# Reordered loads and small work at the seams between the four stages of a hybrid layer

**Trace summary.** How to read it: one execution, slowest core, us unless ns; L and a number is a source line. 1 busy time by engine, 2 the same in 40 slices (tenths; PEclk the granted TensorE clock), 3 DMA queues, 4 the chain that set the end, 5 groups by cost and what they waited for, 6 DMA issues and landing times.

```text
span 3143.0 us, 48583 instructions; the slowest of 8 cores (3112.5 to 3143.0 us)
## 1 busy us (share of the span) xinstructions
PE 2893.1 (92%) x17494; PEld 1719.9 (55%) x17494; DVE 2085.8 (66%) x2392; ACT 1088.5 (35%) x1605; POOL 414.3 (13%) x634
## 2 busy tenths in 40 slices
PE   4997798867699999999998999997799999999999
PEld 2443343325467676676763444444567667676674
DVE  5666388727677777777775644633777777777763
ACT  4874375303224233242331322311323324233230
POOL 2002500031011010110102111100101001010110
PEclk9999899988899999999999999998899999999998
DMA  7676665394541122221226644634312222121211
GB/s 217 191 184 208 224 211 154 130 256 128 191 106 60 58 81 60 70 64 58 81 61 177 180 127 127 179 90 134 100 56 81 61 71 62 58 81 59 64 40 41
DMA packets 220812, 359.92 MB, mean 115 GB/s; under 512 B 145888, under 2 KB 146144, under 8 KB 214112
## 3 DMA queue, kind: packets, MB, share of 16 engines
q1 hardware_dynamic: 213200, 329.01, 33.8%
q0 software_dynamic: 5792, 22.02, 4.0%
q10 hardware_dynamic: 1584, 5.77, 0.6%
HBM read 266.05 MB, written 79.69 MB: 110 GB/s over the span
## 4 chain that ended last, share of the span: by engine, by line
PE 75%; DVE 9%; DMA 6%; issue 4%; POOL 2%; ACT 1%; SPq 1%; DVEq 0%; ACTq 0%; POOLq 0%
PE psm L1424 27%; PE psm L1389 26%; PE psm L1343 5%; PE psm L1547 4%; PE psm L1518 4%; PE mcf L1501 4%; PE mcf L1492 3%; DMA rring<-x_in 2%; DVE hmx L951 2%; POOL rring L633 1%; PE mcf L1313 1%; DVE p2b L785 1%; DVE thr_b L832 1%; DVE p2b L783 1%; SPq L425 1%
## 5 line engine op out<-in xcount | busy, mean ns | idle before, releaser
L1389 PE MATMUL psm<-xqT,t1b 128*128 128x256 bf16 x8192 | 912.5, 275 | 48.6 <-DMA xqT<-xbf 16.8
L1199 ACT ACTIVATE hb<-psm,ppt,ws 128x256 f32<-128x256 f32 x1024 | 519.6, 563 | 1166.6 <-PE psm L1389 1165.9
L1424 PE MATMUL psm<-t2b,hq 128*128 128x512 fp8e4 x4096 | 912.6, 383 | 1.5 <-DVE oring L905 1.5
L1389 PEld LDWEIGHTS psm<-xqT,t1b 128*128 128x128 fp8e4 x8192 | 807.9, 99 | 154.9 <-issue 49.8
L1424 PEld LDWEIGHTS psm<-t2b,hq 128*128 128x128 bf16 x4096 | 404.1, 99 | 475.4 <-issue 42.8
L951 DVE TENSOR_REDUCE hmx<-hb 128x256 f32<-128x2048 f32 (+2 forms) x160 | 465.6, 2910 | 282.3 <-ACT hb L1199 278.4
L633 POOL TENSOR_TENSOR rring<-rring,brow 128x1024 f32<-128x1024 f32 x96 | 227.2, 2368 | 1500.3 <-DMA rring<-xc 732.4
L1343 PE MATMUL psm<-xTa,winb 128*128 128x512 bf16 x1536 | 344.8, 385 | 1.2 <-DVE xTa L766 1.2
L932 DVE TENSOR_TENSOR hb<-hb,diag 128x4096 f32<-128x4096 f32 x64 | 283.0, 4422 | 3.3
L1343 PEld LDWEIGHTS psm<-xTa,winb 128*128 128x128 bf16 x1536 | 152.2, 99 | 188.5 <-issue 13.8
L1357 PE MATMUL psm<-woutb,ybuf 128*128 128x512 bf16 x512 | 139.3, 436 | 34.2 <-DVE oring L882 26.3
(11 more groups left out here) (119 smaller groups left out, 2344.1 us busy)
## 6 DMA issues: line engine op xcount, KB each, us to landing
absb<-w_t SPq DMA_DIRECT2D x32, 1024.0 KB, 6.9
thr_w<-w_t SPq DMA_DIRECT2D x32, 1024.0 KB, 6.1
rring<-x_in SPq DMA_DIRECT2D x32, 512.0 KB, 5.6
xa<-oring SPq DMA_DIRECT2D x32, 512.0 KB, 3.5
xring<-xa SPq DMA_DIRECT2D x32, 512.0 KB, 3.3
rring<-xa SPq DMA_DIRECT2D x32, 512.0 KB, 4.0
xb<-oring SPq DMA_DIRECT2D x32, 512.0 KB, 2.9
xring<-xb SPq DMA_DIRECT2D x32, 512.0 KB, 3.9
```

The source lines that it names most:

```text
L1199: a = scalar.activation(hb[:, hc * 256:(hc + 1) * 256], bank[:, c * 256:(c + 1) * 256], AF.Gelu, bias=b1_pp[:, hc:hc + 1], scale=ws[:, 0:1])
L1389: mm = tensor.matmul(psm[:, o0:o0 + 256], t1b[:, dc * H + hc * 128:dc * H + (hc + 1) * 128], xqT[:, x0:x0 + 256], start=(dc == 0), stop=(d ...
L1424: mm = tensor.matmul(psm[:, o0 + eh * 512:o0 + (eh + 1) * 512], hq[:, (T % 4) * H + hc * 128:(T % 4) * H + (hc + 1) * 128], t2b[:, hc * D ...
```

**Starting point.**

- median of 3 runs: 3132.17 us (3129.61 to 3284.3)
- profiled execution: 3144.59 us; span of its slowest core 3143.0 us
- spans of the 8 cores: 3112.5 to 3143.0 us
- busy share: TensorE 92%, VectorE 66%, ScalarE 35%, GpSimd 13%
- chain that ended last: TensorE 75%, VectorE 9%, DMA 6%, nothing shown 4%
- TensorE idle before `mm1` (L1389): 48.6 us in all
- TensorE idle before the output product (L1357): 34.2 us in all
- load of `rring` from `x_in`, 512 KB: median 5.6 us from issue to landing, 32 of them
- load of Wq, of Wk (2048 KB each as stored): 24.4 us, 38.6 us
- first `mm1` of the first ffn starts: 717.46 us
- first maximum of its second group on VectorE: 826.76 us
- `mm1` of the second group of the second ffn ends: 2278.25 us

**Task.**

```python
x = x + gated_conv(layernorm(x))   # W_in (1024x3072), causal convs of 3 and 4 taps, y = q * conv(k * v), W_out
x = x + ffn(layernorm(x))
x = x + attention(layernorm(x))    # one head of width 1024, causal, softmax(q k / 32) v
x = x + ffn(layernorm(x))

def ffn(x):                        # 1024 -> 4096 -> 1024
    h = gelu(bitlinear(x, W1, b1)); return bitlinear(h, W2, b2)
def bitlinear(x, W, b):            # ternary weights with one scale, 8-bit activations with one scale per token
    ws = mean(|W|); Wq = clip(round(W / ws), -1, 1) * ws
    xs = max(|x|, per token); xq = round(x * 127 / xs) * xs / 127
    return xq @ Wq.T + b
```

**Modification.** Fifteen input tiles instead of eleven are loaded by ScalarE's queue at the start, four of them into a new buffer over the place of `woutb`, and the 16th by SyncE; the constants wait on two semaphores, and TensorE transposes 8 tiles instead of 10 ahead of the first product. Wq and Wk are loaded at the 15th output tile of the second sequence instead of the 9th. The evictions of the bias products stand after the first and the second of five weight parts instead of after the fifth. The V projections of the last three tiles are done one or two tiles earlier, the first half of `t1b` for the second ffn is loaded at attention tile 28 and the second half at tile 30, when the last V projection is over. In the last attention tile, the maximum, spread and quantizing of the second ffn's first group are placed within the product with V, the DMA transpose of tile 98 ahead of the loads of `t2b`, and that of tile 99 behind them.

```diff
 def x_sem(X):
-    return (X, 16) if X < 8 else (8 + X % 3, 16 * ((X - 8) // 3 + 1))
+    return (X, 16) if X < 12 else (12 + X % 3, 16 * ((X - 12) // 3 + 1))
+def v_tiles(r):
+    return {28: (29, 30), 29: (31,), 30: (), 31: ()}.get(r, (r + 1,))
 ...
+    xst2 = at(104 * K + 256, "xst2", [128, 4 * D], F32)     # x_at(X) for 8 <= X < 12
 ...
 SyncE, attn_a:
-                for t, d in ((ppt, pp), (identb, ident_b), (identf, ident_f), (maskb, causal)):
+                sync.dma_start(out=identb[:], in_=ident_b).then_inc(s_id, 16)
+                for t, d in ((ppt, pp), (identf, ident_f), (maskb, causal)):
                     sync.dma_start(out=t[:], in_=d).then_inc(s_const, 16)
-                for X in range(11, 16):
-                    load_x(X)
+                load_x(15)
 SyncE, ffn:
-                if k < NG - 1:
+                if (f, k) != (1, 0) and k < NG - 1:
                     load_x(base + 2 * k + 2 + 3)
                     transpose_x(base + 2 * k + 2)
 ...
-                elif f == 0:
+                elif f == 0 and k:
 SyncE, attn_b:
+                if r == 28:
+                    sync.wait_ge(s_qmm, 64)
+                    load_t1(1, 0)
+                    load_t1(1, 1)
                 if r == 30:
                     sync.wait_ge(s_vmm, 64)
-                    for n in range(4):
-                        load_t1(1, n)
+                    load_t1(1, 2)
+                    load_t1(1, 3)
                 if r == 31:
+                    load_x(96 + 5)
+                    transpose_x(96 + 2)
                     sync.wait_ge(s_av, 32)
                     for n in range(4):
                         load_t2(1, n)
+                    load_x(96 + 6)
+                    transpose_x(96 + 3)
 GpSimd:
                 if w == 4:
                     gpsimd.dma_start(out=brow[:], in_=b_out.partition_broadcast(128)).then_inc(s_brow, 16)
+                    gpsimd.wait_ge(s_xn, 12)
                     gpsimd.dma_start(out=woutb[:] ...
 ...
-                if s == 1 and i == 8:
+                if s == 1 and i == 14:
                     gpsimd.wait_ge(s_y, 64)
                     for p, wt in ((0, wqb), (1, wkb)):
 VectorE, start:
-        vector.wait_ge(s_const, 64)
+        vector.wait_ge(s_id, 16)
+        vector.wait_ge(s_const, 48)
 ...
         for X in range(16):
-            if X + 4 < 16:
+            if X + 4 < 11:
                 stats(X + 4)
             t_evict(X)
+            if 11 <= X + 4 < 16:
+                stats(X + 4)
 VectorE, ffn (bias_dots holds the u_pp lines that stood after the k == 0 block):
                 if k < NG:
                     if (f, k) != (1, 0):
                         h_max(f, k)
+                    if (f, k) == (1, 0):
+                        continue
 ...
                     if f == 0 and k == 0:
                         for n in range(25, 30):
                             thr(n)
+                            if n == 25:
+                                bias_dots()
+                            elif n == 26:
+                                vector.wait_ge(s_gmm, 20)
+                                vector.tensor_copy(cc[:, 1:2], mf(("C", 0))[:, 0:1]).then_inc(s_ce, 1)
 VectorE, attn_b:
                 else:
                     h_max(1, 0)
+                    quant_x(99)
+                    quant_h(1, 0)
 ...
-                if r < TT - 1:
-                    v_evict(r + 1)
+                for t in v_tiles(r):
+                    v_evict(t)
 ScalarE, start:
-        for X in range(11):
+        for X in range(15):
             scalar.dma_start(out=x_at(X), in_=x_in[X * 128:(X + 1) * 128, :]).then_inc(s_xl[x_sem(X)[0]], 16)
 TensorE, attn_a:
                     if s == 0 and n == 0:
-                        trans(10 + 2 * st)
-                        trans(11 + 2 * st)
+                        for X in range(8 + 3 * st, min(11 + 3 * st, 16)):
+                            trans(X)
 TensorE, ffn:
-                elif k == 0:
-                    max_trans(G)
-                    spread(G)
 TensorE, attn_b:
                 for kt in range(qi + 1):
+                    if r == TT - 1 and kt == 6:
+                        max_trans(16)
+                    if r == TT - 1 and kt == 14:
+                        spread(16)
 ...
-                if r < TT - 1:
-                    proj_v(r + 1)
+                for t in v_tiles(r):
+                    proj_v(t)
 TensorE, start:
-        tensor.wait_ge(s_const, 64)
-        for X in range(10):
+        tensor.wait_ge(s_id, 16)
+        for X in range(8):
             trans(X)
+        tensor.wait_ge(s_const, 48)
```

More of the change, by code:

```diff
@@ L89, in proj_q @@
         return ("Q", 8 * b + c)
-    for X in range(10):
+    for X in range(16):
         yield ("T", X)
@@ L100, in misc_order @@
                     yield ("I", 2 * n - 1)
-                if n == 0:
-                    yield ("T", 10 + 2 * st)
-                    yield ("T", 11 + 2 * st)
         for i in range(NT):
@@ L136, in misc_order @@
                 yield proj_q(b, 2 * (r % 4) + 1)
-            if r < TT - 1:
-                yield ("V", 2 * r + 2)
-                yield ("V", 2 * r + 3)
+            for t in v_tiles(r):
+                yield ("V", 2 * t)
+                yield ("V", 2 * t + 1)
 MISC = list(misc_order())
@@ L281, in v_at @@
         return vb[:, sl * D + eh * 512:sl * D + (eh + 1) * 512] if sl < 16 else vb16[:, eh * 512:(eh + 1) * 512]
+    s_id = sem("s_id")
     s_const = sem("s_const")
@@ L305, in build_nc @@
     s_ths = [sem("s_ths0"), sem("s_ths1")]
-    s_xl = [sem("s_xl%d" % n) for n in range(11)]
+    s_xl = [sem("s_xl%d" % n) for n in range(15)]
     s_lnv = sem("s_lnv")
@@ L379, in x_at @@
     def x_at(X):
+        if 8 <= X < 12:
+            return xst2[:, (X - 8) * D:(X - 7) * D]
         return xst[:, X * D:(X + 1) * D] if X < 8 else xring[:, (X % 3) * D:(X % 3 + 1) * D]
@@ L972, in h_max, with bias_dots @@
                     cdot(64)
+        def bias_dots():
+            u16 = mf(("U", 0))[:, 0:16].rearrange("p (c two) -> p c two", two=2)
+            vector.wait_ge(s_gmm, 17)
+            own(vector.tensor_copy(u_pp[:, 8:16], u16[:, :, 1]))
+            fence()
+            vector.tensor_tensor(u_pp[:, 0:8], u16[:, :, 0], u_pp[:, 8:16], OP.add).then_inc(s_ue, 1)
         def ffn(f):
@@ L1002, in ffn @@
                     stats(72)
[L1003 to L1010, removed]
                 if k >= 1:
@@ L1168, in _ @@
             norm(X)
-        scalar.wait_ge(s_const, 64)
+        scalar.wait_ge(s_const, 48)
         scalar.wait_ge(s_init, 2)
```

**Predicted.** TensorE is hardly ever idle inside the long stages, so only its waits at the seams were counted: 8 + 15 + 13 + 14 + 1 = 51 us of 3132, giving 3081 us, 3062 to 3106 in 8 of 10 cases.

**After the run.** The edit saved 1.6% of the run time.

The changed kernel takes 3079 us (3076.9 and 3081.2), against 3130.9 us before: a ratio of 0.9836 with a 95% interval of 0.9807 to 0.9864, about 51 us. In several executions of either kernel, the profiled one of the changed kernel included, one die or both ran disturbed at a lower granted clock; they are left out, and the profile after is read on core 7, of the die that was not disturbed.

A forecast was written before the change was run, and what follows sets the result against it.

The forecast's parts named there:

- five terms: Savings of TensorE's waits at five seams of the kernel: 8, 15, 13, 14 and 1 us.
- the four large ones: Savings at the start, residual loads, bias product and second ffn's first weights: 8, 15, 13 and 14 us.
- the fifth: Second ffn, wait after the first weights: 16.83 us mostly stays, as tile 99's transpose remains behind the second weights; 1 us.
- the cost put on a late Wk: First ffn: Wq and Wk land close to the first product's end, which may cost a few us; 17 became 15.
- Start: TensorE's 6.21 and 4.82 us waits for VectorE's evictions mostly go with tiles loaded ahead: 8 us, not all 11.
- Wq and Wk against the residual: Into the first ffn: moving both weight loads back frees residual loads by about 8 and 9 us; 15 after late landing.
- The bias product's wait: First ffn: TensorE's 22.70 us vanish, but it then waits for VectorE's second-group maximum, about 13 us sooner; 13 us.
- First weights of the second ffn: Into the second ffn: the 15.95 us wait goes, half the weights landing much earlier, the rest beside the last scores; 14 us.
- The next wait: Second ffn: 16.83 us mostly stays, tile 99's transpose still being issued behind the second weights; 1 us gained.
- The way to the other side: Fifteen loads delay the first weights and late Wq and Wk stall G and everything behind it; about 3140 us.

The follow-up runs named there:

- the six experiments: Six kernels, each the changed kernel with one part undone or moved; measured 3069 to 3095.6 us.

**Why the prediction was right.**

**The outcome and its main cause.** The kernel is 51 us faster (ratio 0.9836), because TensorE no longer stands at the seams: on core 7 its wait before the first `mm1` of the second ffn fell from 15.95 to 1.71 us, two residual loads ahead of the first ffn fell from 13.74 and 14.79 us to 3.92 and 6.32 us, a bias product's wait fell from 22.70 to 0.56 us, and two waits at the start (6.21 and 4.82 us) went. The largest single part is loading Wq and Wk later, which gives 16.9 of the 18.7 us won between the second sequence's output product and the first ffn: with that alone undone the stage took 111.3 us, against 94.4 with the change and 113.1 before, and the kernel 3095.6 us. By whole times, undoing one part at a time cost 16.6 us (Wq and Wk), 12.0 us (bias evictions), 12.3 us (first weights of the second ffn), 8.7 us (the start) and nothing (the end of attention), together about 49 of the 51 us, each uncertain by several us. The forecast was 3081 us, from five terms. The runs bear out the mechanism of the four large ones; the fifth, of 1 us, gave nothing, and the cost put on a late Wk did not come. That the sum came within 2 us is in part luck: the start and Wq and Wk gave 2.3 and up to 3.7 us more than their terms of 8 and 15 us, the bias evictions gave 3.3 us less than 13, and 3.4 us were lost in a stretch that the forecast left alone.

**Start: 8 us forecast, 10.3 measured.** The argument was that TensorE's transposes wait for evictions that stand on VectorE behind the statistics of late tiles. With the old start alone put back (11 tiles loaded at once, ten transposes first, the old order of statistics), waits of 6.69 and 4.47 us returned and the first output product started at 272.0 us instead of 262.5. The prediction took off 3 us in case more bytes in flight delay the first tiles. Something like it is there, but in the issuing engine: on core 7 ScalarE issues its 15 loads until 17.85 us and normalizes its first tile at 19.23 us, against 12.07 before, and TensorE's first transpose is at 20.62 us, against 18.89. By the third tile this is made up (23.39 against 24.13 us), and the first product starts at 36.4 us, against 44.7.

**Wq and Wk against the residual: 17 us forecast and 2 us taken off, 16.9 to 18.7 measured and at most 1 taken off.** The stage shrank by 18.7 us, of which 16.9 came back when the two loads alone were put back. They moved behind the residual's loads, and two of those, 13.74 and 14.79 us, became 3.92 and 6.32, together 18.3 us less. Wk then lands after TensorE needs it (a wait of 8.73 us on core 7, 7.3 in the median), as forecast, and costs almost nothing, which wasn't: with Wq and Wk early again the wait vanished and the stretch from the first to the third `mm1` stayed at 150.6 us, against 151.4. With Wk there in time, TensorE stood 3.21 us for ScalarE's eviction of G and 2.39 us for VectorE's maximum instead, so being ready sooner bought it next to nothing.

**The bias product's wait: 13 us forecast of 22.70, 9.7 measured.** The prediction took the later start of VectorE's next maximum, not TensorE's wait, as the price. That was right: with the bias evictions put back behind the fifth weight part, TensorE waited 21.3 us again and the stretch from the first to the third `mm1` grew by 9.9 us, to 161.3. VectorE's maximum did come 12.9 us sooner on core 7, the core that the 13 us were read from, where the stretch shrank by 11.8 us (163.5 to 151.7). In the median of the cores the maximum came 10.5 us sooner (106.8 to 96.3 us after the start of `mm1`), because the last of the five weight parts starts 1.5 us later there than before (89.6 to 91.1), and on core 7 1.1 us earlier. Nearly 1 us more went between the maximum and the third `mm1`. So the term was read from one core that was slower here than most.

**First weights of the second ffn: 14 us forecast, 14.5 measured.** The stretch before that `mm1` shrank by 12.2 us, and the `mm1` itself by 2.3 us (30.4 to 28.1). With the V projections and the loads put back, 217.4 and 30.6 us returned. The second part, the 2.3 us, goes with the clock. Granted clock of before and of after, core 7, in the 7 us in which that `mm1` begins (columns: stretch, its length, busy us and count of TensorE, weight loads, VectorE, ScalarE and GpSimd, granted clock, DMA share, GB/s):

```profile
2185.00:2192.00 7.00, 6.44 (x35) 4.78 (x36) 0.00 (x0) 2.31 (x3) 0.00 (x0) 0.56 0.65 205
```

```profile
2140.00:2147.00 7.00, 5.99 (x55) 5.41 (x56) 2.15 (x4) 3.71 (x7) 1.20 (x4) 1.00 0.55 173
```

After 15.95 us of idle time the engine began at 0.56 in the mean, mostly its lower level of 1.2 GHz, and did 35 products; after 1.71 us it stayed at 2.4 GHz and did 55. The Trainium skill says the same in "TensorE: Matmul & The Clock Gate", Part 1: the throttled state is the default and activity releases it; the trace agrees, with those two numbers.

**The next wait: 1 us forecast, nothing measured.** The stretch from the first to the third `mm1` of the second ffn became 2.2 us shorter, and these are the 2.3 us of the first `mm1` counted above. The prediction said that tile 99's transpose still stands behind `t2b` and that 16.83 us mostly stay; they stayed (17.64). With the transpose issued ahead of `t2b` the wait was gone, the stretch shrank by 7.3 us and the kernel took 3069 us, against 3079. With the whole rearrangement at attention's end undone the stretch from the first to the second `mm1` was 55.5 us, against 56.7 with it: moving the maximum, the spread and one of two transposes bought nothing while the other stayed behind the weights. The Trainium skill, "DMA: Bandwidth & Descriptors", section "Queues, rings and completion order", says that descriptors of one ring are consumed in ring order on each DMA engine; the trace agrees, as the same transpose landed 2.3 us after the last of the four loads that it stood behind. Its issue took 7.67 us behind them and 1.23 us ahead of them.

**The way to the other side** (15 loads delay the first weights, and a late Wk stalls G and all behind it, 3140 us) did not come about, and the prediction gave no sum for its 3140 us. On core 7 Wk landed 39 us after the start of the first `mm1`, 8.5 us after its end; TensorE waited 7 us for it in the median, and waits that it would have had anyway covered this.

The stretch of the first ffn and the first half of attention was 3.4 us longer after the change (1086.6 to 1090.0) and 1085.6 to 1087.8 in the six experiments, which have the changed kernel's code there; it wasn't tied to any part of the change, and its cause is not known.

**What to carry to other kernels.**

A wait of the busiest engine is worth what the next-longest path leaves of it: 22 us of idle time bought 10, 7 us cost at most 1, and 17.6 us bought 7. To price such a wait, look at when the other engines (here VectorE and ScalarE) begin the next step that the busiest one needs, and on more than one core. When two transfers share the DMA engines, the one whose landing releases a short ring goes first, and bulk weights go where their deadline is a whole product away. Moving work ahead pays only if the last item of the chain moves too: look at what still stands behind the bulk loads in the queue.

**What the runs showed of the hardware.**

- An issue of a DMA transpose behind four 1 MB loads held SyncE's queue for 7.67 us (tile 99, after the change) and 12.24 us (tile 98, before it), with no loads ahead of it for 1.23 us.
- 512 KB loads took 13.74 and 14.79 us while two weight loads issued by GpSimd were under way, and 3.92 and 6.32 us without them.
- A wait of 13 to 16 us ahead of a 256-matmul product cost 2.3 us more in the product itself (30.4 against 28.1 us in the median of the cores), where the granted clock was 0.56 in the product's first 7 us on core 7 and 1.00 after the change.
- The medians over the cores of eight profiles agreed within 0.2 us in the last stage (819.6 to 819.8 us of steady work; two cores of the profile before took 834.6 and 836.6), so small shifts can be read in single stages although whole times of one kernel spread by 1 to 23 us.
